# Score matmuls with a contiguous moving operand and a permuted PSUM write, and the score add cut in two

## The chip, the cores and the metric

The kernel runs on one core of one Trainium2 chip. The metric is the device time of one execution in microseconds. The engines are called PE (matrix multiply), DVE (vector), ACT (scalar), POOL (GpSimd) and SP (the queue that issues most DMAs).

## The reference

Two graph layers over 4096 nodes with 256 features each, in fp32:

```python
x = layernorm(x + relu((adj @ x) @ W.T + b))
q, k, v = x @ Wq.T + bq, x @ Wk.T + bk, x @ Wv.T + bv
a = q @ k.T / sqrt(256) + adj + adj
x = layernorm(x + softmax(a) @ v)
```

`adj` is 4096 x 4096, so the 4096 x 4096 score matrix `a` and its softmax are computed row block by row block.

## The kernel before

Every fp32 matrix is held as two parts, HI (rounded to the matmul's fp32r) and LO (the rest), and a product is taken in passes: HI x HI, HI x LO, LO x HI (`three_passes`, L403 to L407). The work has four stages: the small product `x @ W`, the first layer (`adj @ x`, L465 and L467), the projections of the normed x to z (query side) and v, and the second layer, the attention. The change lies in the last, which takes 32 tiles t of 128 query rows; each tile has four chunks c of 1024 keys.

For a chunk, in this order:

- **score** (PE, L540): two PSUM banks of 512 scores, `s_bank[2 * (c % 2) + b]`, each from six matmuls of 512 columns (two feature halves, three passes). The stationary operand is the tile's z, the moving one the transposed x of the keys, `x1T_split`. The two banks of one parity form `s_pair[c % 2]`, so that two chunks are in PSUM at a time.
- **add_adj** (DVE, L903): one custom `tensor_tensor_reduce` over 1024 columns adds the adjacency (halved scores, so that the exponent's factor of 2 counts it twice) and keeps the row maximum in `row_max_of`; a second small instruction reads the accumulator out. It signals `s_ready`.
- **whole_max** (DVE, L914), after the fourth chunk: the row maximum of the tile, as the bias of the exponential.
- **exp** (ACT, L720): one activation of 1024 columns for each chunk. It signals `p_ready`.
- **deal** (SP, L356): four DMAs that hand a chunk's 32-row strips to four partition groups, into `dealt` (two buffers).
- **transpose_p** (DVE, L925): a 32 x 32 stream transpose of the whole chunk, into `pT`.
- **pT_hi_part** (ACT, L727) and **pT_lo** (POOL L1110, DVE L933): the split of the transposed chunk, in two pieces of 512 columns each; POOL takes the LO part of the first, DVE that of the second.
- **attend** (PE, L563): 16 matmuls against v, 8 of 512 columns (L572) and 8 of 256 (L574).

The order on each engine is written out by hand, in `step` of each block. In step t PE runs score(t+1, 0), attend(t-1, 2), score(t+1, 1), attend(t-1, 3), move_sums (L556), score(t+1, 2), attend(t, 0), score(t+1, 3), attend(t, 1). DVE runs pT_lo(t-1, 3), add_adj(t+1, 0), transpose_p(t, 0), pT_lo(t, 0), add_adj(t+1, 1), transpose_p(t, 1), the residual and norm statistics of tile t-1, pT_lo(t, 1), add_adj(t+1, 2), transpose_p(t, 2), pT_lo(t, 2), add_adj(t+1, 3), whole_max(t+1), invert_sum(t), transpose_p(t, 3). SP issues the deals in order, with the loads of the adjacency (`adj_ring`, two chunks), which wait for `s_ready`. POOL ends a tile with `normalise` (L1039), a chain of small Newton steps, between pT_lo(t, 2) and pT_lo(t, 3).

The layout matters for the change. The dealing and the 32 x 32 transpose together want the 1024 scores of a chunk in the order (a, w, j), with four strips a, eight blocks w and 32 columns j, while the keys lie in memory in the order (w, a, j). Before, the reordering is in the read of the moving operand:

```python
lambda part: x1T_split[:, h, part, :].rearrange(
    "p (c w a j) -> p c a w j", c=SC, w=WC, a=QUADS, j=S
)[:, c, b * QUADS // 2:(b + 1) * QUADS // 2, :, :],
```

Bank b holds strips 2b and 2b+1 of all eight blocks; the read takes 16 runs of 32 columns, and the write to the bank is contiguous. PE waits before a chunk until the add of the chunk before the last is done (L545), and signals `s_product` once for both banks (L554).

Of the kernel before, what the change touches and what calls it, by code (L numbers as in the profile page):

```python
# [32 lines left out]
N, D, P = 4096, 256, 128  # L33
TILES = N // P
HALVES = D // P
BANK = 512
# [5 lines left out]
SC = 4  # L42
SCW = N // SC
HC = N // BANK
S = 32
QUADS = P // S
AR = 2
AW = SCW // QUADS
# [19 lines left out]
def two_layers(nc, xT, x, adjT, adj, w0T, wq, wk, wvT, b0, bq, bk, bv, eye, to_tile_in,  # L68
# [70 lines left out]
    row_max_of = little("row_max_of", [P, SC])  # L139
# [7 lines left out]
    with ExitStack() as ctx:  # L147
# [109 lines left out]
        def _(sp):  # L257
# [89 lines left out]
            for c in range(AR, SC):  # L347
                sp.wait_ge(s_ready, c - AR + 1)
                load_adj(0, c)
            for c in range(AR):  # L350
                sp.wait_ge(s_ready, SC + c - AR + 1)
                load_adj(1, c)
# [12 lines left out]
            def feed(i, slot, again, ahead=2):  # L365

                t = 2 * i + slot
                deal(t, slot, 0)
                if ahead >= 2:
                    sp.wait_ge(s_product, SC * (t + 1))  # L370
                    sp.dma_start(z_tile[:, slot].bitcast(F32), z_dram[t + 2]).then_inc(z_loaded[slot], 16)
                if again:
                    sp.wait_ge(o_read, t - 1)
                    sp.dma_start(resid[:, slot], x1b_dram[t]).then_inc(x1b_loaded[slot], 16)
                deal(t, slot, 1)
                if ahead >= 1:
                    sp.wait_ge(s_ready, SC * (t + 1) + 1)
                    load_adj(t + 1, 2)
                deal(t, slot, 2)
                if ahead >= 1:  # L380
                    sp.wait_ge(s_ready, SC * (t + 1) + 2)
                    load_adj(t + 1, 3)
                deal(t, slot, 3)
                if ahead >= 2:
                    for c in range(AR):
                        sp.wait_ge(s_ready, SC * (t + 1) + c + 3)
                        load_adj(t + 2, c)
# [14 lines left out]
        def _(pe):  # L402
# [137 lines left out]
            def score(i, slot, c):  # L540

                t = 2 * i + slot
                if c == 0:
                    pe.wait_ge(z_loaded[slot], 16 * (i + 1))
                need(pe, s_ready, SC * t + c - 1)  # L545
                for b in range(2):
                    for h in range(HALVES):
                        done = three_passes(s_bank[2 * (c % 2) + b],
                                            lambda part: z_tile[:, slot, part, h, :],
                                            lambda part: x1T_split[:, h, part, :].rearrange(  # L550
                                                "p (c w a j) -> p c a w j", c=SC, w=WC, a=QUADS, j=S
                                            )[:, c, b * QUADS // 2:(b + 1) * QUADS // 2, :, :],
                                            h == 0, h == HALVES - 1)
                done.then_inc(s_product, 1)  # L554
# [204 lines left out]
        def _(dve):  # L759
# [143 lines left out]
            def add_adj(i, slot, c):  # L903
# [3 lines left out]
                hold(dve, "vector", s_product, SC * t + c + 1)  # L907
                dve.tensor_tensor_reduce(out=scores[:, slot, c * SCW:(c + 1) * SCW],  # L908
                                         in0=s_pair[c % 2].rearrange("p b n -> p (b n)"),
                                         in1=adj_ring[:, c % AR, :],  # L910
                                         scale=1.0, scalar=-3.0e38, op0=ALU.add, op1=ALU.max,
                                         accum_out=row_max_of[:, c:c + 1]).then_inc(s_ready, 1)

            def whole_max(t, slot):  # L914
                dve.wait_ge(s_ready, SC * (t + 1))
# [280 lines left out]
```

## Time and profile before

| | |
|---|---|
| three runs, median | 1218.45 us (1215.74 to 1219.79) |
| profiled execution, its own time | 1215.99 us |
| its span | 1214.3 us |
| PE busy | 1180.9 us (97%), 6266 matmuls |
| DVE busy | 810.3 us (67%) |
| POOL busy | 599.9 us (49%) |
| ACT busy | 497.0 us (41%) |
| mean granted TensorE clock | 0.991 |
| DMA | 249.33 MB, mean 205 GB/s |

The span is the time from the first to the last instruction in the trace; the profiled execution's own time is 1.7 us longer. Starts are in microseconds from the span's start. A matmul's record is longer than the interval to the next one, since matmuls overlap in the array; throughput is read from the distance between starts. A custom add has two records, the add and the accumulator's read.

### The profile page before, as it was taken

The page shows a single profiled execution, that of the slowest core. Times are in us where ns is not written, and L with a number is a line of the kernel's source. Part 1 is how long each engine was busy: PE and PEld are TensorE (multiplying, and loading weights), DVE is VectorE, ACT ScalarE, POOL GpSimd, SP SyncE. Part 2 cuts the span into 40 slices and gives each one's busy share as a digit, 9 for nine tenths or more (in the row PEclk, how much of TensorE's full clock was granted, in tenths as well). Part 3 has the DMA queues.
Part 4 walks back from the last instruction along what each step waited for, and adds up shares of the span by engine and source line. Part 5 has one row for each costly group of instructions (what it writes and reads, how often), then busy time and mean ns, then how long its engine had stood idle before and what let it go on. Part 6 is the DMA issues. An engine that isn't in the chain of part 4 may idle for free.

```text
span 1214.3 us, 22281 instructions
## 1 busy us (share of the span) xinstructions
PE 1180.9 (97%) x6266; PEld 1005.7 (83%) x6266; DVE 810.3 (67%) x1384; ACT 497.0 (41%) x741; POOL 599.9 (49%) x1086
## 2 busy tenths in 40 slices
PE   7999999999999998999999999999999999999985
PEld 7888888888888886888888888888888888888874
DVE  6666566566555684767767767767767767767654
ACT  6533333333432672343343343343343343343441
POOL 0277777777777520243444444444444444443443
PEclk9999999999999999999999999999999999999997
DMA  7666666666664587989888889888888889788872
GB/s 261 217 214 217 232 213 217 227 219 216 229 220 152 170 249 184 205 206 212 204 204 214 204 211 211 200 213 215 194 219 216 191 216 214 199 215 215 199 157 42
DMA packets 153000, 249.33 MB, mean 205 GB/s; under 512 B 16560, under 2 KB 111536, under 8 KB 152976
## 3 DMA queue, kind: packets, MB, share of 16 engines
q1 hardware_dynamic: 148416, 236.58, 73.5%
q0 software_dynamic: 4560, 12.46, 3.2%
q8 instruction: 12, 0.20, 0.1%
q14 instruction: 12, 0.10, 0.0%
HBM read 160.89 MB, written 20.97 MB: 150 GB/s over the span
## 4 chain that ended last, share of the span: by engine, by line
issue 35%; PE 35%; POOL 19%; DVE 4%; ACT 3%; DMA 2%; POOLq 2%; SPq 1%; ACTq 0%; DVEq 0%
PE o_bank L465 20%; PE o_bank L467 10%; POOL pT_split L1113 9%; POOL normed L1059 3%; POOL newton_a L1046 2%; POOL newton_a L1048 1%; POOL rstd L1054 1%; POOL newton_a L1051 1%; PE s_pair L405 1%; ACT z_raw L689 1%; PE s_pair L407 1%; DMA dealt<-scores 1%; PE s_pair L406 1%; DVE pT L929 1%; DVE scores L908 1%
## 5 line engine op out<-in xcount | busy, mean ns | idle before, releaser
L572 PE MATMUL o_bank<-rhs_split,pT_split 128*128 128x512 f32 x1024 | 367.2, 397 | 13.0 <-POOL pT_split L1113 7.8
L465 PE MATMUL o_bank<-rhs_split,a_split 128*128 128x512 f32 x1024 | 362.1, 399 | 0.0
L1113 POOL TENSOR_TENSOR pT_split<-pT,pT_split 128x512 fp32r<-128x512 f32 x128 | 165.7, 1294 | 380.1 <-ACT pT_split L730 379.2
L574 PE MATMUL o_bank<-rhs_split,pT_split 128*128 128x256 f32 x1024 | 289.3, 282 | 0.0
L467 PE MATMUL o_bank<-rhs_split,a_split 128*128 128x256 f32 x1024 | 287.6, 281 | 0.0
L730 ACT ACTIVATE pT_split<-pT 128x512 fp32r<-128x512 f32 x256 | 147.8, 625 | 328.5 <-DVE pT L929 318.2
L572 PEld LDWEIGHTS o_bank<-rhs_split,pT_split 128*128 128x128 f32 x1024 | 194.4, 190 | 59.8 <-POOL pT_split L1113 15.2
L465 PEld LDWEIGHTS o_bank<-rhs_split,a_split 128*128 128x128 f32 x1024 | 192.4, 188 | 47.8
L657 ACT ACTIVATE a_split<-a_raw 128x1024 fp32r<-128x1024 f32 x128 | 135.6, 1062 | 212.1 <-DMA a_raw<-in_adjT 166.9
L778 DVE TENSOR_TENSOR pT_split<-pT,pT_split 128x512 fp32r<-128x512 f32 x128 | 132.8, 1038 | 125.6 <-ACT pT_split L730 125.6
L929 DVE STREAM_TRANSPOSE pT<-dealt 128x1024 f32<-128x1024 f32 x128 | 158.9, 1242 | 76.0 <-DMA dealt<-scores 75.3
L405 PE MATMUL s_pair<-x1T_split,z_tile 128*128 128x512 f32 x512 | 207.5, 405 | 1.3 <-DVE row_max_of L908 1.2
L407 PE MATMUL s_pair<-x1T_split,z_tile 128*128 128x512 f32 x512 | 204.7, 400 | 0.0
L406 PE MATMUL s_pair<-x1T_split,z_tile 128*128 128x512 f32 x512 | 204.4, 399 | 0.0
L574 PEld LDWEIGHTS o_bank<-rhs_split,pT_split 128*128 128x128 f32 x1024 | 196.1, 191 | 5.6
L467 PEld LDWEIGHTS o_bank<-rhs_split,a_split 128*128 128x128 f32 x1024 | 193.4, 189 | 0.0
L724 ACT ACTIVATE scores<-scores,exp_bias 128x1024 f32<-128x1024 f32 x128 | 145.9, 1143 | 100.6 <-DVE exp_bias L923 100.6
L908 DVE CUSTOM_DVE_ANT_0 scores<-s_pair,adj_ring 128x1024 f32<-128x1024 f32 x128 | 155.5, 1215 | 8.5 <-DMA adj_ring<-in_adj 6.5
L778 DVE TENSOR_TENSOR a_split<-a_raw,a_split 128x1024 fp32r<-128x1024 f32 x128 | 148.5, 1220 | 2.4 <-ACT a_split L657 2.4
L407 PEld LDWEIGHTS s_pair<-x1T_split,z_tile 128*128 128x128 f32 x512 | 96.5, 188 | 24.7
L405 PEld LDWEIGHTS s_pair<-x1T_split,z_tile 128*128 128x128 f32 x512 | 96.7, 189 | 24.1 <-issue 1.8
L406 PEld LDWEIGHTS s_pair<-x1T_split,z_tile 128*128 128x128 f32 x512 | 96.9, 189 | 18.9
(107 smaller groups left out, 1070.7 us busy)
## 6 DMA issues: line engine op xcount, KB each, us to landing
a_raw<-in_adjT SPq DMA_DIRECT2D x128, 512.0 KB, 5.9
adj_ring<-in_adj SPq DMA_DIRECT2D x128, 512.0 KB, 5.2
dealt<-scores SPq DMA_DIRECT2D x512, 128.0 KB, 4.0
z_scratch<-z_stage SPq DMA_DIRECT2D x32, 256.0 KB, 3.2
z_tile<-z_scratch SPq DMA_DIRECT2D x32, 256.0 KB, 3.8
x_raw<-in_xT SPq DMA_DIRECT2D x8, 512.0 KB, 4.4
resid<-in_x SPq DMA_DIRECT2D x32, 128.0 KB, 2.3
x_scratch<-normed POOLq DMA_DIRECT2D x32, 128.0 KB, 2.1
```

The source lines that it names most:

```text
L405: pe.matmul(bank, left(HI), right(HI), start=first, stop=False)
L406: pe.matmul(bank, left(HI), right(LO), start=False, stop=False)
L407: return pe.matmul(bank, left(LO), right(HI), start=False, stop=last)
L465: pe.matmul(o_bank[slot][:, :], a_split[:, slot, c, HI, cols], rhs_split[:, jt, :, :], start=(jt == 0), stop=False)
L467: done = pe.matmul(o_bank[slot][:, D:2 * D], a_split[:, slot, c, LO, cols], rhs_split[:, jt, HI, :], start=False, stop=(jt == TILES - 1))
L572: pe.matmul(o_bank[slot][:, :], pT_split[:, piece % 4, HI, k, :], rhs_split[:, jt, :, :], start=(jt == 0), stop=False)
L574: done = pe.matmul(o_bank[slot][:, D:2 * D], pT_split[:, piece % 4, LO, k, :], rhs_split[:, jt, HI, :], start=False, stop=(jt == TILES - 1))
L730: act.activation(pT_split[:, c % 4, HI], pT[:, c % PP * GT:(c % PP + 1) * GT], ACT.Copy).then_inc(pT_hi, 1)
L778: return dve.tensor_tensor(out, whole, hi.bitcast(F32), ALU.subtract)
L908: dve.tensor_tensor_reduce(out=scores[:, slot, c * SCW:(c + 1) * SCW], in0=s_pair[c % 2].rearrange("p b n -> p (b n)"), in1=adj_ring[:, c ...
L929: dve.transpose(pT[:, :, :].rearrange("p w (q i) -> p q w i", q=QUADS), dealt[:, c % DR].rearrange("p q (w i) -> p q w i", i=S)).then_inc( ...
L1113: pool.tensor_tensor(pT_split[:, PP * c % 4, LO], pT[:, 0:GT], pT_split[:, PP * c % 4, HI].bitcast(F32), ALU.subtract).then_inc(pT_lo_pool, 1)
```

## The change

The moving operand is now read as one run of 512 columns: bank b takes the blocks w = 4b to 4b+3 with all four strips. The reordering moves to the write: the bank is addressed as (w, a, j) while it is stored as (a, w, j), 16 runs of 32 words in a permuted order. So each bank holds one half of each of the four strips, and the add of a chunk becomes two adds of 512 columns, one for each bank, whose output is four runs of 128 columns in `scores`. The adjacency is laid out on the host in bank order. `s_product` and `s_ready` are now counted by bank: PE waits before each bank, DVE before each half add, and every count on SP is doubled. `row_max_of` has eight columns instead of four.

```diff
+SB = 2 * SC
-    row_max_of = little("row_max_of", [P, SC])
+    row_max_of = little("row_max_of", [P, SB])
...
                 if ahead >= 2:
-                    sp.wait_ge(s_product, SC * (t + 1))
+                    sp.wait_ge(s_product, SB * (t + 1))
...
                 if ahead >= 1:
-                    sp.wait_ge(s_ready, SC * (t + 1) + 1)
+                    sp.wait_ge(s_ready, SB * (t + 1) + 2)
                     load_adj(t + 1, 2)
...
-                        sp.wait_ge(s_ready, SC * (t + 1) + c + 3)
+                        sp.wait_ge(s_ready, SB * (t + 1) + 2 * c + 6)
                         load_adj(t + 2, c)
...
-                need(pe, s_ready, SC * t + c - 1)
                 for b in range(2):
+                    need(pe, s_ready, SB * t + 2 * c + b - 3)
                     for h in range(HALVES):
-                        done = three_passes(s_bank[2 * (c % 2) + b],
+                        done = three_passes(s_bank[2 * (c % 2) + b].rearrange("p (a w j) -> p w a j", a=QUADS, j=S),
                                             lambda part: z_tile[:, slot, part, h, :],
-                                            lambda part: x1T_split[:, h, part, :].rearrange(
-                                                "p (c w a j) -> p c a w j", c=SC, w=WC, a=QUADS, j=S
-                                            )[:, c, b * QUADS // 2:(b + 1) * QUADS // 2, :, :],
+                                            lambda part: x1T_split[:, h, part, c * SCW + b * BANK:
+                                                                   c * SCW + (b + 1) * BANK]
+                                            .rearrange("p (w a j) -> p w a j", a=QUADS, j=S),
                                             h == 0, h == HALVES - 1)
-                done.then_inc(s_product, 1)
+                    done.then_inc(s_product, 1)
...
-                hold(dve, "vector", s_product, SC * t + c + 1)
-                dve.tensor_tensor_reduce(out=scores[:, slot, c * SCW:(c + 1) * SCW],
-                                         in0=s_pair[c % 2].rearrange("p b n -> p (b n)"),
-                                         in1=adj_ring[:, c % AR, :],
-                                         scale=1.0, scalar=-3.0e38, op0=ALU.add, op1=ALU.max,
-                                         accum_out=row_max_of[:, c:c + 1]).then_inc(s_ready, 1)
+                for b in range(2):
+                    hold(dve, "vector", s_product, SB * t + 2 * c + b + 1)
+                    dve.tensor_tensor_reduce(out=scores[:, slot, c * SCW:(c + 1) * SCW]
+                                             .rearrange("p (a n) -> p a n", a=QUADS)[:, :, b * P:(b + 1) * P],
+                                             in0=s_bank[2 * (c % 2) + b].rearrange("p (a n) -> p a n", a=QUADS),
+                                             in1=adj_ring[:, c % AR, b * BANK:(b + 1) * BANK]
+                                             .rearrange("p (a n) -> p a n", a=QUADS),
+                                             scale=1.0, scalar=-3.0e38, op0=ALU.add, op1=ALU.max,
+                                             accum_out=row_max_of[:, 2 * c + b:2 * c + b + 1]).then_inc(s_ready, 1)
...
-                dve.wait_ge(s_ready, SC * (t + 1))
+                dve.wait_ge(s_ready, SB * (t + 1))
...
+    def bank_order(a):
+        return a.reshape(-1, SC, QUADS, 2, WC // 2, S).transpose(0, 1, 3, 2, 4, 5).reshape(a.shape)
...
-        "adj": np.ascontiguousarray(score_order(adj)).reshape(TILES, P, N),
+        "adj": np.ascontiguousarray(bank_order(score_order(adj))).reshape(TILES, P, N),
```

On DVE, this is the place in the loop from the split of chunk 2 (`pT_lo`) to the maximum of the next tile, before the change (ISA 128x1024 is the add, ISA 128x1 the read of its accumulator):

```order
L778 TENSOR_TENSOR pT_split<-pT,pT_split 128x512 [waits pT_hi]
L241 REGISTER_ALU [waits adj_loaded1]
L908 ISA scores,row_max_of<-s_pair,adj_ring 128x1024 [waits s_product]
L908 ISA row_max_of 128x1
L915 ISA
L916 TENSOR_REDUCE chunk_max<-row_max_of 128x1 [waits s_ready]
```

And the same place with the change, where lines count one to four higher:

```order
L779 TENSOR_TENSOR pT_split<-pT,pT_split 128x512 [waits pT_hi]
L242 REGISTER_ALU [waits adj_loaded1]
L910 ISA scores,row_max_of<-s_pair,adj_ring 128x4x128 [waits s_product]
L910 ISA row_max_of 128x1
L242 REGISTER_ALU
L910 ISA scores,row_max_of<-s_pair,adj_ring 128x4x128 [waits s_product]
L910 ISA row_max_of 128x1
L919 ISA
L920 TENSOR_REDUCE chunk_max<-row_max_of 128x1 [waits s_ready]
```

The one add and read have become two of each, with a register operation between them, and nothing else on DVE has changed places.

On PE, a score chunk of the second layer before the change, up to the attend that follows it (its first six matmuls are bank 0, the other six bank 1):

```order
L405 MATMUL s_pair<-x1T_split,z_tile 128x512 [waits s_ready]
L406 MATMUL s_pair<-x1T_split,z_tile 128x512
L407 MATMUL s_pair<-x1T_split,z_tile 128x512
L405 MATMUL s_pair<-x1T_split,z_tile 128x512
L406 MATMUL s_pair<-x1T_split,z_tile 128x512
L407 MATMUL s_pair<-x1T_split,z_tile 128x512
L405 MATMUL s_pair<-x1T_split,z_tile 128x512
```

And with the change:

```order
L406 MATMUL s_pair<-x1T_split,z_tile 128x4x4x32 [waits s_ready]
L407 MATMUL s_pair<-x1T_split,z_tile 128x4x4x32
L408 MATMUL s_pair<-x1T_split,z_tile 128x4x4x32
L406 MATMUL s_pair<-x1T_split,z_tile 128x4x4x32
L407 MATMUL s_pair<-x1T_split,z_tile 128x4x4x32
L408 MATMUL s_pair<-x1T_split,z_tile 128x4x4x32
L406 MATMUL s_pair<-x1T_split,z_tile 128x4x4x32 [waits s_ready]
```

The count and order of the matmuls are the same; the written bank has a pattern of 4 x 4 x 32, and the second bank has a wait of its own.

## Rows read from the trace of the kernel before

**Rows 1.** The page: busy time by engine, and the chain that ended last.

```profile
PE 1180.9 (97%) x6266; PEld 1005.7 (83%) x6266; DVE 810.3 (67%) x1384; ACT 497.0 (41%) x741; POOL 599.9 (49%) x1086
...
issue 35%; PE 35%; POOL 19%; DVE 4%; ACT 3%; DMA 2%; POOLq 2%; SPq 1%; ACTq 0%; DVEq 0%
```

**Rows 2.** PE's timeline, one tile: where score chunks and attends start.

```profile
857.73 0.39 PE L572 MATMUL o_bank<-rhs_split,pT_split 128*128 128x512 f32 x1
...
877.55 0.40 PE L405 MATMUL s_pair<-x1T_split,z_tile 128*128 128x512 f32 x1
...
880.39 0.39 PE L572 MATMUL o_bank<-rhs_split,pT_split 128*128 128x512 f32 x1
```

**Rows 3.** PE's timeline, projection with contiguous operands: start, 11 matmuls later.

```profile
406.26 0.39 PE L406 MATMUL s_pair<-x1T_split,w_split 128*128 128x512 f32 x1
...
408.80 0.38 PE L492 MATMUL t_bank<-ident,x_group 128*128 128x128 f32 x2
```

**Rows 4.** What DVE waited for, 500 to 1190 us: total, times, longest.

```profile
DVE pT_split L778 <- ACT pT_split L730: 118.2, 91, 1.3
DVE pT L929 <- DMA dealt<-scores: 69.2, 33, 3.6
```

**Rows 5.** What ACT waited for, 500 to 1190 us.

```profile
ACT pT_split L730 <- DVE pT L929: 301.0, 117, 4.3
ACT scores L724 <- DVE exp_bias L923: 97.4, 30, 3.3
ACT pT_split L730 <- PE o_bank L574: 10.2, 5, 4.6
```

**Rows 6.** ACT's and DVE's timelines around the longest of those last waits.

```profile
1188.32 1.15 ACT L730 ACTIVATE pT_split<-pT 128x512 fp32r<-128x512 f32 x2 [4.63 <-PE o_bank L574]
...
1186.96 1.25 DVE L929 STREAM_TRANSPOSE pT<-dealt 128x1024 f32<-128x1024 f32 x1 [1.87 <-DMA dealt<-scores]
```

**Rows 7.** DVE's timeline, the same tile: from one first transpose to the next.

```profile
864.05 1.25 DVE L929 STREAM_TRANSPOSE pT<-dealt 128x1024 f32<-128x1024 f32 x1 [2.26 <-DMA dealt<-scores]
...
878.04 1.21 DVE L908 CUSTOM_DVE_ANT_0 scores<-s_pair,adj_ring 128x1024 f32<-128x1024 f32 x1
879.18 0.08 DVE L908 DVE_READ_ACCUMULATOR2_ANT row_max_of<- 128x1 f32 x1
...
882.70 0.69 DVE L778 TENSOR_TENSOR pT_split<-pT,pT_split 128x512 fp32r<-128x512 f32 x1 [1.30 <-ACT pT_split L730]
883.31 1.22 DVE L908 CUSTOM_DVE_ANT_0 scores<-s_pair,adj_ring 128x1024 f32<-128x1024 f32 x1
...
886.58 1.25 DVE L929 STREAM_TRANSPOSE pT<-dealt 128x1024 f32<-128x1024 f32 x1 [2.04 <-DMA dealt<-scores]
```

**Rows 8.** ACT's timeline: the first exponential of the next tile.

```profile
879.97 1.15 ACT L724 ACTIVATE scores<-scores,exp_bias 128x1024 f32<-128x1024 f32 x1 [3.25 <-DVE exp_bias L923]
```

**Rows 9.** SP's timeline: the deal of that chunk.

```profile
881.31 2.50 SPq L362 DMA_DIRECT2D dealt<-scores  x4
```

**Rows 10.** DVE's timeline: first transposes of tiles 1 and 31.

```profile
501.28 1.25 DVE L929 STREAM_TRANSPOSE pT<-dealt 128x1024 f32<-128x1024 f32 x1 [1.59 <-DMA dealt<-scores]
...
1181.17 1.25 DVE L929 STREAM_TRANSPOSE pT<-dealt 128x1024 f32<-128x1024 f32 x1 [3.57 <-DMA dealt<-scores]
```

**Rows 11.** POOL's and PE's timelines: the last LO part of a tile, and its attend.

```profile
884.34 1.32 POOL L1113 TENSOR_TENSOR pT_split<-pT,pT_split 128x512 fp32r<-128x512 f32 x1
...
885.99 0.39 PE L572 MATMUL o_bank<-rhs_split,pT_split 128*128 128x512 f32 x1
```

**Rows 12.** PE's timeline: the last attend of the kernel.

```profile
1202.88 0.50 PE L572 MATMUL o_bank<-rhs_split,pT_split 128*128 128x512 f32 x1 [3.23 <-POOL pT_split L1113]
```

**Rows 13.** PE's timeline after a wait: two score matmuls, and the granted clock around them.

```profile
477.87 0.63 PE L406 MATMUL s_pair<-x1T_split,z_tile 128*128 128x512 f32 x1
478.30 0.63 PE L407 MATMUL s_pair<-x1T_split,z_tile 128*128 128x512 f32 x1
...
450.00:500.00 50.00, 44.85 (x209) 36.25 (x208) 27.51 (x43) 17.95 (x29) 5.14 (x4) 0.97 0.83 207
```

More of the change, by code:

```diff
@@ L347, in _ @@
             for c in range(AR, SC):
-                sp.wait_ge(s_ready, c - AR + 1)
+                sp.wait_ge(s_ready, 2 * (c - AR + 1))
                 load_adj(0, c)
             for c in range(AR):
-                sp.wait_ge(s_ready, SC + c - AR + 1)
+                sp.wait_ge(s_ready, 2 * (SC + c - AR + 1))
                 load_adj(1, c)
@@ L380, in feed @@
                 if ahead >= 1:
-                    sp.wait_ge(s_ready, SC * (t + 1) + 2)
+                    sp.wait_ge(s_ready, SB * (t + 1) + 4)
                     load_adj(t + 1, 3)
```

## The prediction

> **What bounds the kernel now.** I read the page first. PE is busy 97% of the span, DVE 67% [rows 1], which says that PE is the bound. But the chain that ended last gives PE only 35%, "issue" 35% and POOL 19%, so the answer has to come from the order of events in the stage that the change touches, the second layer.
>
> There PE looks full. One tile takes it 880.39 - 857.73 = 22.66 us [rows 2]. The twelve score matmuls of a chunk take 880.39 - 877.55 = 2.84 us, 0.2367 us each [rows 2]. Matmuls of 512 columns that read the same x1T_split in one run and write their bank in one run take (408.80 - 406.26) / 11 = 0.2309 us [rows 3]. So the permuted read costs some 0.0058 us a matmul now.
>
> DVE is the other candidate, though it is idle a third of the time. The reader is to see whom DVE waits for: ACT's HI parts and the dealt DMAs, and no wait on PE in 690 us [rows 4]. ACT in turn waits for DVE, and for PE in five cases only [rows 5]; of these the longest, 4.63 us, ended at 1188.32 us, when DVE's transpose of 1186.96 us had just run its 1.25 us [rows 6], so this one was DVE's too. Hence a loop runs through DVE, ACT and the DMAs with no PE in it. It goes: first transpose of a tile (864.05), LO part, add 1, transpose 1, residual and statistics, LO part, add 2, transpose 2, LO part, add 3 (878.04 to 879.18) [rows 7], maximum, first exponential of the next tile (879.97) [rows 8], its deal (issued from 881.31 for 2.50 us) [rows 9], landing, first transpose of the next tile (886.58) [rows 7]. 15.92 us are compute and 6.61 us exponential and DMA; the idle 2.04 us before that transpose are not slack but the end of the loop, for what releases it began with add 3.
>
> From tile 1 to tile 31 the first transposes are (1181.17 - 501.28) / 30 = 22.66 us apart [rows 10], the same as PE's tile. Two bounds lie on each other. Which one sets the end? The LO part of chunk 3 ends on POOL at 884.34 + 1.32 = 885.66 us and PE's attend on it starts at 885.99 us [rows 11]: PE is 0.3 us from waiting. And the last attend of the kernel did wait, 3.23 us, for POOL [rows 12], whose work follows from DVE's transposes. So the end hangs on the loop of DVE. PE runs beside it with a third of a microsecond to spare.
>
> **The change on PE.** The same 1536 score matmuls now read in one run. If the permuted write is free, each goes from 0.2367 to 0.2309 us [rows 2, 3]: 48 x 0.0058 = 0.28 us a tile, 8.9 us over 32 tiles, and PE's tile falls to 22.38 us. No row has a permuted write. Its nearest row from below is the contiguous write (0.2309 us a matmul [rows 3]), from above a matmul at half rate: 0.43 us from start to start [rows 13], which is TensorE at the lower of its two clock levels, 1.2 GHz, after a wait. I take the lower one, since the permutation moves runs of 32 words, as the read does now for 0.0058 us. Should the write cost just what the read did, PE stays at 22.66 us and the change does nothing there; my sum would be the same, because either way this term counts for nothing while the DVE loop is longer. The finer waits before each bank and the finer `s_product` are free too: add 3 ends at 879.18 us and PE needs its bank again only a chunk and an attend later; DVE finds the product of a chunk finished, never waiting for it [rows 4].
>
> **The change on DVE.** The columns stay; an add becomes two. A LO part of 512 columns starts at 882.70 us and the next instruction at 883.31 us: 0.61 us. An add of 1024 columns takes 879.18 - 878.04 = 1.14 us to its read [rows 7]. Two halves are 1.22 us, 0.08 us more. The second accumulator read has a record of 0.08 us; it may hide beside the next instruction (0) or not (0.08). So a chunk costs 0.08 to 0.16 us more; I take 0.12, the middle. The outer bound is that nothing overlaps: halves of 0.69 us, the record of the 512-column instruction, plus a read of 0.08 each, 2 x 0.77 - 1.14 = 0.40 us. A gain is excluded, as no column is saved. I stay near the lower end because its rows are instructions of this same queue back to back. The doubled waits and register operations run in the sequencer while the half before is running, so I give them nothing; if they showed, they would be inside the upper bound.
>
> The Trainium skill, "VectorE: DVE Perf Modes", section on the TRN2 errata, puts a fixed term of about 150 cycles on each DVE instruction and advises large tiles; as an estimate from that page, 150 cycles at 0.96 GHz are 0.156 us for the extra instruction, and the sum would be 93 x 0.156 = 14.5 us. The distance of 0.61 us for 512 columns says that in a full queue about half of that is hidden; the rule speaks against this change and the row agrees in sign.
>
> Which adds lie in the loop? Adds 1, 2 and 3 of every step do. Add 0 starts at 883.31 us, ahead of the 2.04 us in which DVE waits for the deal [rows 7], and that wait covers it (without that cover, 31 x 0.12 = 3.7 us would come on top). Steps 0 to 30 have adds: 31 x 3 = 93. The rest of what the change touches is small or off the path: the maximum takes eight values instead of four, SP's loads of adj_ring wait for the same events by doubled counts and issue as many DMAs in the same places, and POOL and ACT are not changed.
>
> **Sum.** 93 x 0.12 = 11.2 us. The profiled execution took 1215.99 us, so it would be 1227.2 us. It stands 2.5 us under the median of the three runs, 1218.45 us, so I predict 1229.6 us for the median. The loop becomes 22.66 + 0.36 = 23.02 us a tile, PE's need 22.38 us, and the difference of 0.64 us turns into PE waiting for POOL's and DVE's LO parts. That is what takes the place of PE's gain.
>
> **Rivals.** First, **PE decides after all**: its 8.9 us go, 1209.6 us. For it speaks PE's 97% and that in mid-kernel it never idles. Against it, that DVE's loop is as long and has no wait on PE. It decides only if the loop follows PE in a way that the waits don't name, for instance through ACT's waits for free pT_split buffers: 10.2 us of them exist [rows 5]. The loop would then have to shrink from 22.66 to 22.38 us while its adds get longer.
>
> Second, **no measurable change**: the half adds fit into the loop, or the dealt DMAs land earlier by as much. Time 1218.5 us. Their part of the loop, 6.61 us here [rows 7 to 9], varies with the DMA load, and three runs differ by 4 us.
>
> Third, **the permuted write is slow** and PE becomes the bound by itself. This decides from the point where PE's tile exceeds 23.02 us, so at (23.02 - 22.38) / 48 = 0.013 us a matmul above the contiguous one. Its price at the outer bound, 0.43 - 0.23 = 0.20 us [rows 3, 13], is 0.20 x 1536 = 307 us, 1525 us in all; at twice the threshold PE's tile is 22.38 + 1.28 = 23.66 us, 1.0 us over today's, 31 us and 1249 us in all. Against it speaks the price of the permuted read, half of the threshold. The Trainium skill, "Advanced Engine Details and Errata", section on memory cachelines, says that any non-contiguous pattern in PSUM slows matmuls significantly, and also that best throughput wants every two consecutive elements contiguous. The first sentence is this rival, the second, met here with runs of 32, is my case; no row of the kernel before shows which holds.
>
> Fourth, **the clock falls**, because PE now waits in every tile. The lower level was seen after PE's waits near 477 us [rows 13]; waits of a few tenths in every tile are unlike that. If a third of each tile's 80 score and attend matmuls ran at 0.43 instead of 0.23 us, a tile would need 5 us more, some 150 us and 1370 us in all.
>
> **Numbers.** The forecast gets 0.66, PE's gain 0.12, no change 0.14, the slow write 0.06, the clock 0.02. A difference of 0.3%, 3.7 us, is about what a measurement of this kernel can tell. So faster 0.12, same 0.14, slower 0.66 + 0.06 + 0.02 = 0.74. The forecast's own range goes from 93 x 0.08 = 7.4 us, 1225.9 us, to an extra of 0.25 us an add, 23.3 us, 1241.7 us; 0.40 us, 1255.7 us, is left out as unlikely. The range for 8 in 10 must also reach the case of no change with the scatter of runs: 1216 to 1242 us. Outside are PE's gain and the slow cases.
>
> **What would show it.** In the profile after, score matmuls that start 0.231 us apart show the write free; 0.237 us, that it costs what the read cost; 0.244 us or more, the third rival. The custom adds should be 256, some 0.69 us each in their records, and the distance from the first start to what follows the second read 1.22 to 1.30 us. The first transposes of tiles should lie 22.9 to 23.1 us apart, and before most attends of chunk 3 PE should wait for POOL's LO part. My prediction is wrong if these distances stay at 22.66 us or below, or if DVE begins to wait for PE's products: then PE bounds the kernel and the loop was never free.

## The result, and the profile after

The changed kernel takes 1223.56 us (median of 6 runs, 1222.75 to 1224.88), the kernel before 1217.59 us (median of 6 runs). The ratio is 1.0055 with an interval of 1.0039 to 1.0071: slower, by 6.0 us. The profiled execution took 1223.65 us, its span is 1221.6 us, 7.3 us over the span of before.

The page after, busy time and two groups (columns: busy us, mean ns of one, idle before it and its releaser):

```profile
PE 1181.8 (97%) x6266; PEld 1001.5 (82%) x6266; DVE 820.8 (67%) x1640; ACT 496.5 (41%) x741; POOL 600.2 (49%) x1086
...
L573 PE MATMUL o_bank<-rhs_split,pT_split 128*128 128x512 f32 x1024 | 375.1, 406 | 19.5 <-POOL pT_split L1117 12.6
...
L910 DVE CUSTOM_DVE_ANT_0 scores<-s_pair,adj_ring 128x512 f32<-128x512 f32 x256 | 165.5, 682 | 8.0 <-PE s_pair L408 5.3
```

DVE has 256 more records (128 adds and 128 reads) and 10.5 us more busy time. PE's busy time has hardly moved, against [rows 1]. The half adds have records of 682 ns, as expected.

DVE's timeline after, one tile, as in [rows 7]:

```profile
867.19 1.25 DVE L933 STREAM_TRANSPOSE pT<-dealt 128x1024 f32<-128x1024 f32 x1 [1.97 <-DMA dealt<-scores]
...
871.02 0.68 DVE L910 CUSTOM_DVE_ANT_0 scores<-s_pair,adj_ring 128x512 f32<-128x512 f32 x1
871.63 0.08 DVE L910 DVE_READ_ACCUMULATOR2_ANT row_max_of<- 128x1 f32 x1
871.63 0.68 DVE L910 CUSTOM_DVE_ANT_0 scores<-s_pair,adj_ring 128x512 f32<-128x512 f32 x1
872.24 0.08 DVE L910 DVE_READ_ACCUMULATOR2_ANT row_max_of<- 128x1 f32 x1
872.24 1.23 DVE L933 STREAM_TRANSPOSE pT<-dealt 128x1024 f32<-128x1024 f32 x1
...
875.65 0.68 DVE L779 TENSOR_TENSOR pT_split<-pT,pT_split 128x512 fp32r<-128x512 f32 x1
...
890.04 1.25 DVE L933 STREAM_TRANSPOSE pT<-dealt 128x1024 f32<-128x1024 f32 x1 [1.98 <-DMA dealt<-scores]
```

Starts are to be compared here, not records. Each half takes 0.61 us, the pair 872.24 - 871.02 = 1.22 us, where one add took 1.14 us [rows 7]. Both accumulator reads start together with the instruction behind them, so they cost nothing. DVE still waits for the deal, 1.97 and 1.98 us here.

The first transposes of tiles 1 and 31, as in [rows 10]:

```profile
499.57 1.25 DVE L933 STREAM_TRANSPOSE pT<-dealt 128x1024 f32<-128x1024 f32 x1 [1.62 <-DMA dealt<-scores]
...
1189.46 1.25 DVE L933 STREAM_TRANSPOSE pT<-dealt 128x1024 f32<-128x1024 f32 x1 [3.43 <-DMA dealt<-scores]
```

The distance of tiles is (1189.46 - 499.57) / 30 = 23.00 us, against 22.66 us. The 7.3 us of span divide exactly: the loop starts 1.7 us earlier (499.57 against 501.28), its 30 tiles take 10.0 us more, and the rest behind it is 1.0 us shorter (32.14 against 33.13 us).

PE's timeline after, from a wait for POOL over attends and score chunks, as in [rows 2]:

```profile
866.14 0.50 PE L573 MATMUL o_bank<-rhs_split,pT_split 128*128 128x512 f32 x1 [0.15 <-POOL pT_split L1117]
...
872.03 0.39 PE L573 MATMUL o_bank<-rhs_split,pT_split 128*128 128x512 f32 x1
...
874.84 0.40 PE L406 MATMUL s_pair<-x1T_split,z_tile 128*128 128x512 f32 x1
...
877.62 0.39 PE L573 MATMUL o_bank<-rhs_split,pT_split 128*128 128x512 f32 x1
...
883.22 0.39 PE L573 MATMUL o_bank<-rhs_split,pT_split 128*128 128x512 f32 x1
```

The attend of the kernel before that ends at the score chunk of [rows 2] starts here:

```profile
874.78 0.39 PE L572 MATMUL o_bank<-rhs_split,pT_split 128*128 128x512 f32 x1
```

A score chunk takes 877.62 - 874.84 = 2.78 us instead of 2.84 us [rows 2]. But the attend before it takes 874.84 - 872.03 = 2.81 us, and before the change it took 877.55 - 874.78 = 2.77 us. Attend and chunk together take 877.62 - 872.03 = 5.59 us, next time 5.60, where they took 5.61 us. Most of what the read gained, the attend gave back.

The waits after, 500 to 1190 us (total us, times, longest):

```profile
DVE pT_split L779 <- ACT pT_split L731: 116.8, 90, 1.3
...
DVE pT L933 <- DMA dealt<-scores: 66.7, 31, 3.4
...
ACT pT_split L731 <- PE o_bank L575: 46.2, 14, 3.9
...
PEld o_bank L573 <- POOL pT_split L1117: 21.4, 28, 4.7
...
PE o_bank L573 <- POOL pT_split L1117: 8.0, 10, 4.4
```

DVE waits for ACT and for the deal as before [rows 4] and not for PE. PE's weight loads (PEld) wait for POOL's LO part 28 times in some 30 tiles, where before they did so 6 times (6.7 us in all): PE follows, DVE's loop leads.

One row seems to say otherwise: ACT's waits that end with PE have grown from 10.2 us [rows 5] to 46.2 us. They cost nothing. Between 520 and 1180 us, ACT starts the HI part of a chunk 0.11 to 0.12 us after the end of DVE's transpose of it, in the kernel before and in the changed one alike, whether the row names DVE or PE. Nor is DVE ever late for want of a product: in the kernel before, in the same stretch, each add starts at least 1.7 us after the record of its chunk's last matmul ends.

### The profile page after: what moved, and what is told of

It reads as the page before. It is cut to its first block, busy times and chain, and to the rows that moved or that the text cites. A ratio compares the mean times of both kernels' runs of the same rounds, so it can differ in the third digit from the quotient of the medians.

```text
span 1221.6 us, 22987 instructions
## 1 busy us (share of the span) xinstructions
PE 1181.8 (97%) x6266; PEld 1001.5 (82%) x6266; DVE 820.8 (67%) x1640; ACT 496.5 (41%) x741; POOL 600.2 (49%) x1086
## 4 chain that ended last, share of the span: by engine, by line
PE 35%; issue 35%; POOL 19%; DVE 3%; DMA 2%; ACT 2%; POOLq 2%; SPq 1%; DVEq 0%; ACTq 0%
PE o_bank L466 20%; PE o_bank L468 10%; POOL pT_split L1117 9%; POOL normed L1063 3%; POOL newton_a L1050 2%; PE s_pair L406 2%; POOL newton_a L1052 1%; POOL rstd L1058 1%; POOL newton_a L1055 1%; PE s_pair L408 1%; PE s_pair L407 1%; DMA dealt<-scores 1%; DVE pT L933 1%; ACT z_raw L690 1%; DVE scores L910 1%
## 5 line engine op out<-in xcount | busy, mean ns | idle before, releaser
L573 PE MATMUL o_bank<-rhs_split,pT_split 128*128 128x512 f32 x1024 | 375.1, 406 | 19.5 <-POOL pT_split L1117 12.6
L406 PE MATMUL s_pair<-x1T_split,z_tile 128*128 128x512 f32 x512 | 205.4, 401 | 1.0 <-DVE row_max_of L910 0.8
L408 PE MATMUL s_pair<-x1T_split,z_tile 128*128 128x512 f32 x512 | 201.0, 393 | 0.0
L407 PE MATMUL s_pair<-x1T_split,z_tile 128*128 128x512 f32 x512 | 200.1, 391 | 0.0
L910 DVE CUSTOM_DVE_ANT_0 scores<-s_pair,adj_ring 128x512 f32<-128x512 f32 x256 | 165.5, 682 | 8.0 <-PE s_pair L408 5.3
```

The lines of the kernel that those rows point to most:

```text
L406: pe.matmul(bank, left(HI), right(HI), start=first, stop=False)
L407: pe.matmul(bank, left(HI), right(LO), start=False, stop=False)
L408: return pe.matmul(bank, left(LO), right(HI), start=False, stop=last)
L573: pe.matmul(o_bank[slot][:, :], pT_split[:, piece % 4, HI, k, :], rhs_split[:, jt, :, :], start=(jt == 0), stop=False)
```

## The experiments

Each kernel was run beside the kernel before on one chip. The edits are shown shortened. For each trace I took the same quantities: **tile**, the distance of first transposes (tiles 1 to 31, over 30); **compute**, the mean from a first transpose to the first exponential of the next tile; **landing**, the mean from that exponential to the first transpose it feeds. On PE, **S** and **A** are mean distances in ns from a score matmul to the next one, and from a 512-column matmul of attend to the matmul behind it, pauses left out. The medians of the kernel before, taken beside each group of runs, lie between 1216.7 and 1217.6 us; the ratios are to these. Each trace is one execution: the landing of single tiles scatters by some 0.3 us, so a mean over 30 tiles is good to about 0.05 us.

| kernel | median us | ratio (interval) | tile | compute | landing | S | A |
|---|---|---|---|---|---|---|---|
| before | 1217.6 | 1 | 22.66 | 15.91 | 6.76 | 236.3 | 230.2 |
| changed | 1223.56 | 1.0055 (1.0039 to 1.0071) | 23.00 | 16.14 | 6.86 | 231.6 | 235.0 |
| split_only | 1223.81 | 1.0049 (1.0031 to 1.0068) | 22.98 | 16.13 | 6.87 | 236.2 | 231.3 |
| plain_write | 1223.42 | 1.0043 (1.0025 to 1.0061) | 23.03 | 16.14 | 6.89 | 231.8 | 235.1 |
| quarter_adds | 1239.13 | 1.0162 (1.0139 to 1.0186) | 23.51 | 16.61 | 6.92 | 231.5 | 234.9 |
| one_add_deal2 | 1233.61 | 1.0130 (1.0109 to 1.0151) | 23.20 | 15.98 | 7.23 | 231.7 | 235.0 |
| late_residual | 1226.6 | 1.0086 (1.0067 to 1.0105) | 23.01 | 15.96 | 7.08 | 231.8 | 234.7 |
| late_residual_before | 1221.22 | 1.0039 (1.0024 to 1.0054) | 22.77 | 15.70 | 7.08 | 236.3 | 230.2 |
| late_quarter | 1248.82 | 1.0247 (1.0215 to 1.0278) | 23.62 | 16.41 | 7.22 | 231.7 | 234.5 |
| act_deal | 1238.7 | 1.0177 (1.0162 to 1.0192) | 23.46 | 16.13 | 7.36 | 231.9 | 234.4 |
| act_deal_before | 1231.0 | 1.0120 (1.0104 to 1.0135) | 23.27 | 15.89 | 7.39 | 236.2 | 230.9 |
| tail | 1223.04 | 1.0054 (1.0036 to 1.0072) | 22.94 | 16.13 | 6.81 | 231.8 | 235.0 |
| stats_gap | 1217.12 | 0.9997 (0.9988 to 1.0006) | 22.77 | 15.93 | 6.85 | 231.8 | 234.8 |
| gap_and_end | 1213.95 | 0.9974 (0.9960 to 0.9989) | 22.74 | 15.94 | 6.82 | 231.6 | 234.6 |

### The two halves of the change apart

**split_only** keeps the read and write of before and cuts the add:

```diff
-    one add of s_pair (1024 columns), adj_ring in its old order
+    for b in range(2):
+        tensor_tensor_reduce(out=scores[:, slot, half b], in0=s_bank[2 * (c % 2) + b],
+                             in1=adj_ring[:, c % AR, half b], accum_out=row_max_of[:, 2 * c + b])
```

> The permuted read and the contiguous write of the kernel before are kept; only the add is cut into two of 512 columns and the counts go by bank. DVE loop theory: PE's tile stays at 22.66 us and the loop is the changed kernel's, 22.9 to 23.0 us between first transposes, so the time is the changed kernel's: ratio 1.004 to 1.007 to the kernel before (about 1224 us). PE theory (PE sets the end, and the changed kernel lost time by its permuted write): nothing changed on PE, so ratio 1.000. A third reading, that the finer counts by bank save time on PE: below 1.000.

Measured: ratio 1.0049, tile 22.98 us, compute +0.23 us. The cut add alone gives the whole loss, with S and A as before. Put the other way, the changed kernel has PE's faster read on top of this one, and its time is the same (1223.56 against 1223.81 us): beside the half adds, PE's read is worth nothing. The landing is 0.10 us longer here too, so this growth does not need PE's edit; no kernel with cut adds has less than 6.81 us. But each mean is good to 0.05 us only.

**one_add_deal2** keeps PE's new read and its permuted write, with one add of 1024 columns in bank order; the deal picks its strips out of the two banks instead:

```diff
-    dma(dealt[strip a], scores[chunk, strip a])                        # one run of 256
+    dma(dealt[strip a], scores[chunk] as (b a n) [:, :, a, :])         # two runs of 128
```

> PE as in the changed kernel (contiguous read, permuted write), but one add of 1024 columns a chunk again: scores stay in bank order, and each deal DMA reads two runs of 128 columns instead of one of 256. DVE loop theory: the compute part of the loop goes back to 15.90 us; if the deals land as fast as before, first transposes are 22.65 us apart and the ratio is 0.998 to 1.001, no better than before although PE's tile needs only 22.5 us. If the smaller pieces make the deals land later by x us, the loop grows by x and the time by 31 x (1 us: ratio 1.025), while PE theory would still have a ratio of 0.996 or less.

Measured: compute is back to 15.98 us, near the 15.91 us of the one add before. But the kernel takes 1.0130, because the landing goes from 6.76 to 7.23 us. The deals' time to landing (min, median, max) in this kernel:

```profile
DMA to landing us min/median/max: 3.1/4.8/7.7
```

and in the changed kernel:

```profile
DMA to landing us min/median/max: 2.9/4.1/6.8
```

Shorter runs in the deal cost 0.7 us in the median, and the loop feels what falls on its first deal. The loop's DMA part matters as much as its DVE part. This run has the faster read and one add, and it is slower; but since its deal is slower too, no run shows what PE's read alone would do to the kernel before.

### The price of an add, and of the write

**quarter_adds** cuts each add once more, into 256 columns:

```diff
-    for b in range(2): add(512 columns of bank b)
+    for b in range(2):
+        for q in range(2): add(256 columns, strips 2q and 2q+1 of bank b)
```

> The changed kernel with each bank's add cut once more, four adds of 256 columns a chunk. DVE loop theory: two more instructions an add at 0.08 us each, so 93 x 0.16 = 15 us on top of the changed kernel, about 1239 us, ratio 1.017 to 1.018, compute part of the loop 16.65 us. If accumulator reads show once adds are short (0.08 us each), up to 30 us more, ratio 1.030. PE theory: PE has 0.4 us a tile to spare and nothing changes, 1.005.

Measured: 15.6 us over the changed kernel, ratio 1.0162 where 1.017 to 1.018 was expected. DVE's timeline:

```profile
868.92 0.41 DVE L912 CUSTOM_DVE_ANT_0 scores<-s_pair,adj_ring 128x256 f32<-128x256 f32 x1
869.26 0.08 DVE L912 DVE_READ_ACCUMULATOR2_ANT row_max_of<- 128x1 f32 x1
...
870.29 0.08 DVE L912 DVE_READ_ACCUMULATOR2_ANT row_max_of<- 128x1 f32 x1
```

Four quarters take 870.29 - 868.92 = 1.37 us: 0.343 us each, where a half takes 0.61 and a whole 1.14. Doubling the columns adds 0.267 and 0.53 us, so a queued add costs about 0.075 us and 1.04 ns a column. Two more adds a chunk are 0.15 us, times 93 is 14 us: nearly all of the 15.6. The Trainium skill, "VectorE: DVE Perf Modes", section on the TRN2 errata, gives a fixed term of about 150 cycles, 0.156 us as an estimate at 0.96 GHz. The records agree with it (a half add: 0.68 us for 0.53 us of columns), the distances do not: in a full queue half of it lies beside the instruction before, and the path pays the distance.

**plain_write** is the changed kernel with the bank written in the order of the read, so that the scores stand in the wrong key order; the amount of work is the same:

```diff
-    three_passes(s_bank[...].rearrange("p (a w j) -> p w a j", a=QUADS, j=S), ...
+    three_passes(s_bank[...], ...
```

> The changed kernel with the permutation of the PSUM write left out: contiguous read, contiguous write. The scores then meet the wrong entries of the adjacency and the keys are in another order, so the output is not the reference's. If the permuted write is free, score matmuls are 0.231 us apart as in the changed kernel and the ratio is the same, 1.004 to 1.007. If the write costs something, they come closer, to 0.226 us, but the time stays by the DVE loop theory and falls by up to 7 us by PE theory.

Measured: S is 231.8 ns against 231.6 ns, the time 1223.42 us. A write permuted in runs of 32 words costs nothing. The Trainium skill, "Advanced Engine Details and Errata", section on memory cachelines, says both that any non-contiguous PSUM pattern slows matmuls and that every two consecutive elements should be contiguous; this run agrees with the second sentence and, for runs of 32, not with the first.

### Can the time be had back inside the loop?

**late_residual** moves residual and statistics of tile t-1 behind DVE's last transpose of the step (with POOL's `finish` a tile later and SP's load of `resid` behind the second deal), so that some 2.2 us leave the loop. late_residual_before does the same to the kernel before, late_quarter to quarter_adds:

```diff
     transpose_p(t, 1)
-    residual(*behind); residual_stats(*behind)
     pT_lo(t, 1)
...
     transpose_p(t, 3)
+    residual(*behind); residual_stats(*behind)
```

> The changed kernel with the residual and statistics of the tile before moved on DVE from behind the second transpose to behind the last, where DVE waits anyway; POOL's normalise comes one tile later, and SP's load of resid behind the second deal. DVE loop theory: 2.3 us of work leave the loop, of which 1.3 us come back as a wait for ACT, so the loop could run at 22.1 us; PE then sets the pace with its own 22.56 us a tile, of the changed kernel's faster score read. Against the kernel before that is 0.1 us a tile, 3 us: ratio 0.996 to 0.999, and 8 to 9 us faster than the changed kernel. If the theory is wrong and the split costs elsewhere: ratio 1.005 as the changed kernel.

> The same move on the kernel before. DVE loop theory: two bounds lay on each other, and only one is taken away; PE still needs 22.65 us a tile, so ratio 0.998 to 1.001. PE theory expects the same here. A ratio well under 0.998 would say that the loop held back the kernel before by more than PE did.

> The late residual and four adds of 256 columns a chunk. DVE loop theory: the 15 us that quarter adds cost in the changed kernel are now mostly covered, since the loop would be 22.1 + 0.5 = 22.6 us, about PE's 22.56: ratio 0.997 to 1.001. If instead every microsecond on DVE counts, ratio 1.011.

All three missed: 1.0086, 1.0039 and 1.0247. Compute fell by 0.2 us, not 2.2, and the landing grew by as much, so that the tile of late_residual (23.01 us) is that of the changed kernel. Its further loss lies behind the loop, where the last residual now comes late: from the first transpose of tile 31 to the end it takes 36.10 us, against 32.14 us in the changed kernel. In DVE's timeline of late_residual:

```profile
870.32 1.37 DVE L779 TENSOR_TENSOR pT_split<-pT,pT_split 128x512 fp32r<-128x512 f32 x1 [1.30 <-ACT pT_split L731]
...
882.82 2.00 DVE L779 TENSOR_TENSOR pT_split<-pT,pT_split 128x512 fp32r<-128x512 f32 x1 [0.37 <-issue]
...
885.97 1.24 DVE L933 STREAM_TRANSPOSE pT<-dealt 128x1024 f32<-128x1024 f32 x1
```

Two things took the place. First, the LO part of chunk 1 now follows its transpose at once: it waits 1.30 us for ACT and takes 1.37 us, since it runs beside POOL's LO part of the same chunk; in the changed kernel, 2.2 us later, it waited for nothing and took 0.68 us (875.65). Residual and statistics had been filling a gap. Second, there is another route from the maximum to the next first transpose: last transpose, HI and LO part of chunk 3, add 0. It was 2.0 us shorter than the deal (the idle time of 1.98 us). With the moved work and a LO part of 2.00 us in it, nothing is idle before 885.97; so it is in 14 of 30 tiles.

**act_deal** (and act_deal_before) lets ACT issue two of the four DMAs of the first deal behind its exponential, so that the last of the four is issued earlier:

```diff
     exp(t, slot, 0)
+    hold(act, "scalar", p_ready, SC * t + 1)
+    for a in (1, 3):
+        act.dma_start(dealt[strip a, 0], scores[strip a]).then_inc(p_dealt[0], 16)
```

> The changed kernel, but two of the four DMAs that deal chunk 0 are issued by ACT right behind the first exponential, instead of all four by SP. It takes nothing from PE or DVE and shortens only the other part of the loop. DVE loop theory: two issues of 0.62 us fewer in a row, so exponential to first transpose falls from 6.86 to about 5.6 us and the loop from 23.0 to 21.8 us; PE then decides with its 22.56 us a tile, and the faster score read shows at last: 0.4 us a tile less than the changed kernel, 12 us, about 1212 us, ratio 0.995 to 0.997 to the kernel before. If the loop is not what sets the end: ratio 1.005.

> The same two DMAs on ACT in the kernel before. DVE loop theory: the loop falls to 21.5 us, but PE's 22.65 us a tile stay, so ratio 0.998 to 1.000, and this kernel is 0.1 us a tile, 3 us, slower than the same edit of the changed kernel: the order of the two is turned round. If PE had nothing to do with it either, the ratio would be 0.97.

Missed too: 1.0177 and 1.0120. ACT's timeline of act_deal:

```profile
868.54 1.15 ACT L725 ACTIVATE scores<-scores,exp_bias 128x1024 f32<-128x1024 f32 x1 [3.34 <-DVE exp_bias L933]
...
869.89 1.47 ACTq L741 DMA_DIRECT2D dealt<-scores  x2
871.54 1.15 ACT L731 ACTIVATE pT_split<-pT 128x512 fp32r<-128x512 f32 x2 [1.75 <-PE o_bank L575]
```

and DVE's:

```profile
872.73 1.97 DVE L785 TENSOR_TENSOR pT_split<-pT,pT_split 128x512 fp32r<-128x512 f32 x1 [2.66 <-ACT pT_split L731]
```

The HI part of chunk 3 starts 3.0 us after the exponential, where it took 884.96 - 883.33 = 1.6 us in the changed kernel. Against the idle 2.0 us of the second route, 1.4 us of later ACT and 1.3 us of slower LO part (1.97 us against 0.69 at 886.15 us in the changed kernel) are too much; it became the longer one. The releaser "PE o_bank" in ACT's row is the kind to distrust: ACT's own issues stood right before it, and the HI part of chunk 3 starts 1.3 to 1.5 us after its transpose in all tiles, also where the row names "issue" in place of PE.

**stats_gap** takes from this what is left: only the statistics move, into the 1.3 us in which DVE waits for ACT before the LO part of chunk 2:

```diff
                 if not first:
                     residual(*behind)
-                    residual_stats(*behind)
                 pT_lo(t, 1)
...
                 transpose_p(t, 2)
+                if not first:
+                    residual_stats(*behind)
                 pT_lo(t, 2)
```

> The changed kernel with only the statistics (1.3 us) moved on DVE, from ahead of the second LO part to the wait of 1.3 us ahead of the third; the residual stays. The earlier move failed because the second LO part then ran at the same time as POOL's and took 1.37 instead of 0.69 us, and because DVE had no wait left. Here the compute part should fall by 2.3 - 1.3 - 0.7 = 0.3 us, the loop to 22.7 us, and the time by 31 x 0.3 = 9 us against the changed kernel: 1215 us, ratio 0.997 to 1.000. If the loop theory is wrong: 1.005.

It did that, at the upper edge of what was expected: ratio 0.9997, 6.4 us under the changed kernel. DVE's timeline:

```profile
872.86 1.36 DVE L779 TENSOR_TENSOR pT_split<-pT,pT_split 128x512 fp32r<-128x512 f32 x1 [0.41 <-ACT pT_split L731]
...
877.65 0.15 DVE L775 TENSOR_SCALAR guess<-half_bits 128x1 int32<-128x1 int32 x1
877.89 1.36 DVE L779 TENSOR_TENSOR pT_split<-pT,pT_split 128x512 fp32r<-128x512 f32 x1
```

The last statistic (877.65) ends as the HI part is ready, so the LO part of chunk 2 waits for nothing. The LO part of chunk 1 pays 0.41 us of wait and 0.68 us of length for it. Compute falls by 0.21 us, and 30 x (23.00 - 22.77) = 6.9 us of tiles are gone. With PE's work as in the changed kernel, this shows that DVE's loop sets the changed kernel's time. Its time is that of the kernel before, no better.

### The end of the kernel

**tail** moves POOL's normalise and store of tile 30 behind its last LO part, which the last attend waits for:

```diff
+    pieces(TILES - 1)
+    pT_lo(TILES - 1, 3)
+    finish(TILES // 2 - 1, 0, True)      # was ahead of pT_lo(TILES - 1, 3)
```

> The changed kernel with POOL's normalise of tile 30 moved behind its last LO part. In the changed kernel PE waited 4.63 us before its last attend for that LO part. Expected by the reading that the tail is POOL's: 3 to 4 us less than the changed kernel, ratio 1.002 to 1.003. If the end hangs on something else, 1.005.

Missed: 1.0054. The last store, in the changed kernel and then in this one:

```profile
L398 SPq DMA_DIRECT2D out<-normed x1: 354/354/354, 1219.4 to 1219.4; - x1
```

```profile
L398 SPq DMA_DIRECT2D out<-normed x1: 355/355/355, 1213.1 to 1213.1; - x1
```

The last store is issued 6.3 us earlier, but the span ends at 1220.9 instead of 1221.6 us. What is left is POOL. The trace has a closing drain of each engine that the views leave out; POOL's, as start and end in us of the span and ns:

```
changed kernel   1209.6 to 1217.5   7830
tail             1212.9 to 1220.7   7830
gap_and_end      1202.7 to 1211.6   8877
```

It begins when POOL's program is through; in tail that is only once the store of 1210.64 us has landed, so its drain ends last.

**gap_and_end** is stats_gap and tail together, with the store of tile 30 given to SP, so that POOL's last DMA is a tile earlier:

```diff
+    pool: pT_lo(TILES - 1, 3); normalise(2 * TILES - 2, 0)             # no DMA
+    sp.wait_ge(ln_done, 2 * TILES - 1)
+    sp.dma_start(out[TILES - 2], normed[:, 0, :]).then_inc(last_stored, 16)
     sp.wait_ge(ln_done, 2 * TILES)
```

> The statistics of a tile in DVE's wait ahead of the LO part of chunk 2 (as in the run that moved them alone, which took 1217.1 us), the normalise of tile 30 behind POOL's last LO part, and the store of tile 30 moved from POOL to SP, so that POOL issues its last DMA some 20 us before the end. Theory (the end of the kernel is set by POOL: first by its LO parts behind tile 30's chain, which tail removed, then by the instruction of 7.8 us that follows its late DMA): the last attend starts 3 to 4 us earlier and nothing of POOL stands behind the last store, so the loop stays at 22.77 us a tile and the time falls by 5 to 6.5 us against the run with the statistics moved alone, to 1210.5 to 1212 us, ratio 0.994 to 0.995 to the kernel before. Rival (POOL's closing instruction takes its 7.8 us however early the last DMA was, or SP's stores set the end as late): 1216 to 1217 us, ratio 0.999 to 1.000. In both, the changed kernel's adds and matmuls are as they were.

Between the two: 1213.95 us, ratio 0.9974 (0.9960 to 0.9989), some 3 us under stats_gap where 5 to 6.5 were expected. SP issues the last store at 1206.80 us, and the span ends at 1211.8 us:

```profile
1202.58 1.22 POOL L1066 TENSOR_SCALAR normed<-acc,mean_var,rstd 128x256 f32<-128x256 f32 x1 [0.22 <-POOL rstd L1061]
...
1206.80 0.35 SPq L400 DMA_DIRECT2D out<-normed  x1
```

POOL has issued no DMA near the end, and yet its drain ends 1211.6 - 1203.8 = 7.8 us after its last instruction. So the drain is no cost of a late DMA, as I had thought, and 2.9 us of it still stand behind SP's last work, which is done at 1208.7 us. This kernel is faster than both: by 3.3 us than the one before (1217.24 us beside it), and by 9.6 us than the changed one. No run applied stats_gap or its end to the kernel before, so how much of that the old adds would keep is not known.

## Why the prediction was right, and where it was off

- **What bounds the kernel: right.** The loop through DVE, ACT and the deal sets the changed kernel's time. split_only shows it from one side (DVE alone changed: 0.49% lost, and the same time with PE's read as with the slower one), stats_gap from the other, by getting the loss back with PE untouched. For the kernel before, the evidence is its waits, and that some 0.3 us more in its loop (split_only) showed in the time; what PE needs for a tile there is as long as the loop, as the prediction says.
- **The cut add: right in kind, its size off.** The term was 0.12 us an add, the middle of 0.08 and 0.16; it measures 1.22 - 1.14 = 0.08 us, the lower end. The second accumulator read hides fully. So 93 adds are 7.4 us, not 11.2.
- **The loop's DMA part was taken as unchanged: it seems to have grown.** The means are 0.10 us a tile longer, 3 us, in both the changed kernel and split_only, about twice what a mean is good to; in stats_gap, tail and gap_and_end, with the same adds, it is 0.05 to 0.09 us. The growth lies between the issue and the landing of the deal: from the exponential to the first issue it is 1.34 us in both, from the last issue to the transpose 3.53 us before and 3.63 us after. Why the same four DMAs would land later behind cut adds is open.
- **The tile came out as forecast by luck:** 23.02 us forecast, 23.00 measured, but DVE's share of the growth is 0.23 us instead of 0.36, and the landing makes up the difference.
- **The sum** was 11.2 us; the median grew by 6.0 us and the span of the profiled executions by 7.3. The forecast of 1229.6 us is 6.0 us too high, 5.2 us of them from the sum and 0.9 us from the median it was added to. The measured 1223.56 us lies even under the forecast's own range (from 1225.9 us) and is inside the range for 8 in 10 because that one also covers the case of no change. Of the span's 7.3 us, the tiles gave 10.0. An earlier start of 1.7 us was not in the sum; other runs with the same adds (split_only, plain_write, tail) began it between 500.85 and 501.11 us, so I read it as scatter of the stages before. Nor was the shorter rest of 1.0 us: before, the second transpose of tile 31 waited 1.87 us for its deal [rows 6], which is gone, while the last attend, after a wait of 4.63 us, now takes 5.1 us at a granted clock of 0.50 (before, 4.6 us at 0.63 after 3.23 us), which works against it.
- **PE's gain: the step failed, without effect on the time.** The read did go to 0.231 us as said, but the tile of PE did not fall to 22.38 us. With 5.59 to 5.60 us for attend and chunk, what PE needs for a tile is an estimated 4 x 5.595 + 0.22 = 22.6 us, where 0.22 us is what a tile had beyond its four pairs before (22.66 - 4 x 5.61). The rival in which PE decides would therefore have been worth some 2 us instead of 8.9, and its 1209.6 us could not have been reached by this edit.
- **The other rivals.** The way that the first rival named, ACT's waits for pT_split buffers, is closed: ACT starts 0.11 to 0.12 us after DVE's transpose in every tile. That nothing measurable would change is excluded by the interval. The slow write is refuted by plain_write. The clock did not fall: from 500 to 1190 us the granted clock is 1.00.

## What to carry to other kernels

When two engines show the same period, look at which one has waits that lead back to the other; a cheaper operation on the follower is worth nothing. Price an instruction on a loop by the distance of starts in a full queue, never by its record, and then look at what the next shorter route has in hand: here it was 2 us, and the moves of late_residual and act_deal used it up. Work taken off the loop pays only if it lands in a wait that ends by itself.

## What the runs showed of the hardware

- **A faster read slows its neighbour.** With score matmuls at 231.6 instead of 236.3 ns, the 512-column matmuls of attend go from 230.2 to 235.0 ns, in every kernel with the contiguous read and in none with the permuted one (231.3 in split_only), whether the write is permuted or not. The cause is open; no run separated it.
- **A LO part on DVE beside one on POOL** takes 1.36 us instead of 0.68 (stats_gap, 872.86 against 875.65 in the changed kernel), and 2.00 us beside POOL's in late_residual. It is so in every tile: in the changed kernel, those of chunks 0 and 2 run beside a LO part of POOL and take 1.35 to 1.37 us, those of chunks 1 and 3 do not and take 0.68 to 0.69 us.
- **Runs of 128 instead of 256 floats in the deal** moved the median landing from 4.1 to 4.8 us at the same bytes (changed kernel and one_add_deal2).
- **POOL's closing drain** ends some 7.8 us after its last work (8.15 us in the changed kernel, 1217.46 against 1209.31), so POOL's work should end about 8 us before that of the others.
